# A two-layer graph network: splitting the second layer's messages into bf16 parts on VectorE or in PSUM

### What is the reference?

```python
def _L1_gnn_ref(feat, coeff, W, h_bias, loop_weight, src, dst, etypes):
    seg = dst * R + etypes
    msgs = feat[src]
    agg_rel = jax.ops.segment_sum(msgs, seg, num_segments=N * R)
    agg_rel = agg_rel.reshape(N, R, F)
    agg = jnp.einsum('nrf,rb->nbf', agg_rel, coeff).reshape(N, B * F)
    h = agg @ W.reshape(B * F, O)
    h = h + h_bias
    h = h + feat @ loop_weight
    return jax.nn.relu(h)
...
h = jnp.maximum(_layernorm(x, axis=-1), 0.0)
x = x + _L1_gnn_ref(h, L1_gnn_coeff, L1_gnn_W, L1_gnn_h_bias, L1_gnn_loop_weight, src, dst, edge_type_32)
```

### What does the change do?

The split of the second layer's messages is made by other engines. Before, ScalarE rounds `p_out` to the high part, TensorE adds minus identity times that part to `p_out`, ScalarE rounds the remainder to the middle part, TensorE takes that off in the same way, and ScalarE rounds what is left to the low part. After, VectorE writes `p_out` less the high part to SBUF (`rest1`), ScalarE rounds that to the middle part, and VectorE writes the difference as the low part (`last_part1`). ScalarE's middle part moves behind its copies of the turned rows, and its third rounding goes. The next messages wait for the remainder to be read and no longer for all parts.

```diff
@@ ScalarE, layer1
                 a.activation(msg_hi[b][:, :, 0:D], message, ACT.Copy).then_inc(msg_hi_ready, 1)
-                act.wait_ge(hi_taken, s + 1)
-                a.activation(msg_mid[b][:, :, :], message, ACT.Copy).then_inc(msg_mid_ready, 1)
                 if has(s, 2):
                     copy_turned1(s + 2, b)
-                act.wait_ge(mid_taken, s + 1)
-                a.activation(msg_lo[b][:, :, :], message, ACT.Copy).then_inc(parts_ready, 1)
+                act.wait_ge(msg_rest_ready, RS + s + 1)
+                a.activation(msg_mid[b][:, :, :], msg1[b][:, :, :], ACT.Copy).then_inc(msg_mid_ready, 1)
@@ TensorE, messages1
                 pe.wait_ge(g_ready, s + 1)
-                wait(pe, parts_ready, RS + s)
+                wait(pe, msg_rest_ready, RS + s)
...
-            def take_off(ready, part, signal, s, b):
-                pe.wait_ge(ready, RS + s + 1)
-                mm(p_out[:, 0:TG * D].rearrange("p (u f) -> p u f", f=D), minus[:, :], part[b][:, :, 0:D],
-                   start=False, stop=(part is msg_mid), skip_group_check=True).then_inc(signal, 1)
@@ TensorE, layer1
                     unit_steps(0, o, regs)
-                if has(s, 0):
-                    take_off(msg_hi_ready, msg_hi, hi_taken, s, b)
                 if has(s, 2):
                     turn1(s + 2, b, i + 1)
                 if has(s, -1):
                     unit_steps(1, o, regs)
-                if has(s, 0):
-                    take_off(msg_mid_ready, msg_mid, mid_taken, s, b)
                 if has(s, 2):
                     coefficients(s + 2, b)
@@ VectorE
+            def rest1(s, b):
+                dve.wait_ge(msg_hi_ready, RS + s + 1)
+                v.tensor_tensor(msg1[b][:, :, :], p_out[:, 0:TG * D].rearrange("p (u f) -> p u f", f=D),
+                                msg_hi[b][:, :, 0:D], ALU.subtract).then_inc(msg_rest_ready, 1)
+
+            def last_part1(s, b):
+                dve.wait_ge(msg_mid_ready, RS + s + 1)
+                v.tensor_tensor(msg_lo[b][:, :, :], msg1[b][:, :, :], msg_mid[b][:, :, :], ALU.subtract).then_inc(parts_ready, 1)
+
             def layer1(s, b, i):
...
                 if has(s, -1):
                     unit_steps(s - 1, 0, regs)
+                if has(s, 0):
+                    rest1(s, b)
                 if has(s, 2):
                     types(s + 2, b, i + 1)
                 if has(s, -1):
                     unit_steps(s - 1, 1, regs)
+                if has(s, 0):
+                    last_part1(s, b)
```

More of the change, by code:

```diff
@@ L75, in gnn_kernel @@
         zero16 = sb("zero16", [P, R * W], F16)
-        minus = sb("minus_ident", [P, P], BF16)
         iota512 = sb("iota512", [P, GN], F16)
@@ L287, in gnn_kernel @@
         x1_stored = [sem(f"x1_stored{b}") for b in range(4)]
-        hi_taken = sem("hi_taken_off")
-        mid_taken = sem("mid_taken_off")
         hot1_ready = sem("second_hot_ready")
@@ L903, in messages1 @@
                         m = mm(p_out[:, u * D:(u + 1) * D], G[b][:, q, u * P:(u + 1) * P], wpair[:, q, :],
-                               start=(u == 0 and q == 0), stop=False, skip_group_check=True)
+                               start=(u == 0 and q == 0), stop=(u == TG - 1 and q == QB - 1), skip_group_check=True)
                 m.then_inc(made_msg, 1)
-            def take_off(ready, part, signal, s, b):
-                pe.wait_ge(ready, RS + s + 1)
-                mm(p_out[:, 0:TG * D].rearrange("p (u f) -> p u f", f=D), minus[:, :], part[b][:, :, 0:D],
-                   start=False, stop=(part is msg_mid), skip_group_check=True).then_inc(signal, 1)
             def unit_steps(h, b, regs):
@@ L984, in _ @@
             v.memset(one_column[:, P - 1:P], 1.0)
-            v.tensor_scalar(minus[:, :], diff[:, :], 0.0, -1.0, ALU.is_equal, ALU.mult)
             v.memset(ones16[:, :], 1.0)
```

### Where does the old version spend its time?

One profiled execution on the slowest core, in us unless ns is written; L12 is line 12 of the kernel. 1 busy time (PEld: TensorE's weight loads), 2 busy tenths in 40 slices (PEclk: granted clock), 3 DMA queues, 4 the chain that ended last, 5 costly groups with the idle time before them and its releaser, 6 DMA issues.

```text
span 2864.3 us, 72990 instructions
## 1 busy us (share of the span) xinstructions
PE 2110.9 (74%) x22421; PEld 1662.5 (58%) x22422; DVE 1788.2 (62%) x4178; ACT 1008.1 (35%) x1975; POOL 1385.7 (48%) x1341
## 2 busy tenths in 40 slices
PE   4566655257677777777779889988988888888880
PEld 1334443146556555556645567777777777777770
DVE  6889875256666666666678855555555555555545
ACT  1228874234444444444434432222221212111110
POOL 5778887766666656666322234433333333333200
PEclk7777776577877888877865659999888989888875
DMA  5222222261111111111045531111111111111019
GB/s 214 35 33 39 36 36 37 20 205 22 22 22 22 22 21 22 22 22 22 12 131 165 165 103 35 35 34 34 29 32 27 28 27 29 28 26 28 26 36 328
DMA packets 150472, 159.56 MB, mean 56 GB/s; under 512 B 41370, under 2 KB 117290, under 8 KB 150410
## 3 DMA queue, kind: packets, MB, share of 16 engines
q1 hardware_dynamic: 82632, 90.92, 10.1%
q0 software_dynamic: 52608, 42.08, 9.7%
q10 hardware_dynamic: 15170, 25.85, 2.4%
HBM read 103.83 MB, written 54.91 MB: 55 GB/s over the span
## 4 chain that ended last, share of the span: by engine, by line
PE 44%; issue 17%; DVE 14%; POOL 10%; DVEq 7%; DMA 6%; ACT 2%; SPq 0%; POOLq 0%; ACTq 0%
PE p_out L903 13%; PE p_sum L926 11%; PE p_sum L838 8%; POOL rows L527 5%; POOL message_sums L538 4%; PE coefficients L894 4%; DMA node_table<-message_sums 2%; PE p_out L872 2%; PE p_out L876 2%; DVE edge_stats L1144 2%; DVEq L1308 2%; DVEq L1384 1%; DVE weighted L1318 1%; DVE node_table L1165 1%; DVE node_table L1308 1%
## 5 line engine op out<-in xcount | busy, mean ns | idle before, releaser
L571 POOL DMA_INDIRECT rows<-h_rows,gather_rows x392 | 369.9, 944 | 695.3 <-PE p_tr L887 588.9
L527 POOL DMA_INDIRECT rows<-in_x,sorted_gather_rows x576 | 556.9, 967 | 307.5 <-issue 158.6
L838 PE MATMUL p_sum<-msg_hi,weighted 128*128 128x65 bf16 x2704 | 414.1, 224 | 218.1 <-DVE node_table L1308 170.1
L926 PE MATMUL p_sum<-msg_hi,same 128*128 128x64 bf16 x2344 | 363.7, 212 | 122.5 <-issue 82.5
L838 PEld LDWEIGHTS p_sum<-msg_hi,weighted 128*128 x2704 | 301.2, 112 | 253.0 <-issue 248.2
L838 PE MATMUL p_sum<-msg_mid,weighted 128*128 128x64 bf16 x2704 | 414.8, 222 | 0.0
L838 PE MATMUL p_sum<-msg_lo,weighted 128*128 128x64 bf16 x2704 | 414.0, 219 | 0.0
L903 PEld LDWEIGHTS p_out<-wpair,weighted 128*128 128x128 f32 x3136 | 391.0, 203 | 18.5 <-issue 6.2
L903 PE MATMUL p_out<-wpair,weighted 128*128 128x64 f32 x3136 | 385.2, 284 | 0.6 <-ACT msg_lo L711 0.6
L1378 DVE TENSOR_TENSOR weighted<-coefficients,hT 128x2048 f32<-128x2048 f32 x98 | 224.6, 2292 | 250.4 <-PE coefficients L894 250.4
L926 PE MATMUL p_sum<-msg_mid,same 128*128 128x64 bf16 x2344 | 362.0, 207 | 0.0
(11 more groups left out here) (204 smaller groups left out, 3848.0 us busy)
## 6 DMA issues: line engine op xcount, KB each, us to landing
segment_types<-in_edge_type SPq DMA_DIRECT2D x97, 192.0 KB
message_sums<-weighted ACTq DMA_DIRECT2D x13, 980.0 KB, 16.2
node_table<-message_sums SPq DMA_DIRECT2D x6, 2080.0 KB
x_rows<-weighted SPq DMA_DIRECT2D x48, 256.0 KB
h_rows<-hb SPq DMA_DIRECT2D x48, 256.0 KB
weighted<-x_rows SPq DMA_DIRECT2D x48, 256.0 KB
out<-weighted ACTq DMA_DIRECT2D x48, 256.0 KB
rows<-in_x,sorted_gather_rows POOLq DMA_INDIRECT x576
```

The source lines that it names most:

```text
L527: pool.indirect_dma_start(out=rows[b][:, u, e, :], out_offset=None, in_=x[:, :], in_offset=bass.IndirectOffsetOnAxis(ap=place, axis=0)).th ...
L571: pool.indirect_dma_start(out=rows1[b][:, u, :], out_offset=None, in_=h1_dram[:, :], in_offset=bass.IndirectOffsetOnAxis(ap=gidx[:, 0, t:t ...
L838: m = mm(step_sum[:, ds(half, 1), r, 0:w].rearrange("p k w -> p (k w)"), hot[:, ds(half, 1), at:at + P].rearrange("p k n -> p (k n)"), par ...
L926: m = mm(step1[:, ds(half, 1), r, :].rearrange("p k w -> p (k w)"), hot1[:, ds(half, 1), at:at + P].rearrange("p k n -> p (k n)"), part[b] ...
```

### How fast was the old version?

| what | value |
|---|---|
| median of 3 runs | 2869.07 us (2865.93 to 2870.97) |
| the profiled execution | 2866.13 us, span 2864.3 us |
| busy share of the span: PE, DVE, ACT, POOL | 74%, 62%, 35%, 48% |
| second layer's edge stage | about 1,700 to 2,790 us, 98 segments |
| 1700 to 1800 us: PE, DVE, ACT busy; granted clock | 93.43, 50.11, 25.12 us; 0.89 |
| 2200 to 2300 us: the same | 88.07, 52.89, 20.45 us; 0.90 |
| 2600 to 2700 us: the same | 86.67, 52.12, 18.57 us; 0.85 |

### What was predicted before the run?

It took TensorE and the chain of waits through it to bound the second layer's edge stage. 54 us gained less 19 us (VectorE's first subtraction, lower clock) made 35 us less: 2,834 us, range 2,812 to 2,861 us.

### Faster or slower?

Run time went up by 3.5%.

The change makes the kernel slower. The median is 2973.32 us (2948.29 to 2981.93, 4 runs) against 2870.02 us before; the ratio is 1.0351, 95% interval 1.0322 to 1.0379. The profiled execution has a span of 2968.7 us against 2864.3 us.

A forecast was written before the change was run, and what follows sets the result against it.

The forecast's parts named there:

- TensorE bounds the stage: Second layer's edge stage, about 1,700 to 2,790 us: TensorE busy 87 to 93%, the chain of waits nearly unbroken through it.
- The two products go, and that gives at most 54 us: Second layer's edge stage: TensorE's products with minus identity leave the chain, some 0.55 us a segment over 98 segments.
- 5 us for a lower granted clock as TensorE pauses less: Second layer's edge stage: with fewer pauses TensorE gets a lower granted clock, a loss of 5 us.
- The first subtraction uses up the slack of 0.78 us and costs 10 to 15 us: Ahead of types and comparisons for the second half's first step: TensorE sometimes waits for VectorE, 0.1 to 0.15 us a segment.
- The second subtraction is free: It falls where VectorE waits 243.5 us in 97 places for the coefficients, so it was counted as costing nothing.
- The way to a slower kernel is VectorE held by the last subtraction, 2,898 us: VectorE, held until ScalarE's middle part, delays weighing and comparisons: 0.85 us a segment against 0.55 gained; slower had chance 0.08.

### Why was the prediction wrong?

Forecast was 2,834 us, faster by 35 us; measured was 2973 us, slower by 103 us. The main cause is TensorE's granted clock. In the second layer's edge stage its mean fell from 0.90 to 0.75, so that some 594 instead of 216 us ran at 1.2 GHz; the message products went from a mean of 284 to 316 ns, the coefficients from 419 to 508 ns. TensorE was busy 81 us longer in this stage although 62 us of its work had been taken away, and its idle time rose by 24 us only.

What let the clock fall is in large part that the two products with minus identity are gone, which streamed 256 columns each in the stretch between messages and coefficients. In the changed kernel two products of 256 columns in their places, which nobody reads, brought 2973 down to 2927 us and the clock from 0.75 up to 0.84; with 16 columns in place of 256 the time was 2997 us and the clock 0.75. The old products taken out alone, with nothing added on any engine, made the kernel slower, by 34 us going by the two shorter of its four times (a ratio of 1.0117) and by 66 us going by the median of all four (2936.8 us); with the two unread products put in there it took 2872.5 us, the same as before within the interval.

The second cause is VectorE's new work on the chain of waits. Added to the kernel before, with the products kept, it cost 26 us; in the changed kernel with unread products, 57 us over the kernel before were left. Taken alone, the missing products make 34 to 66 us and the subtractions 26 us, together 60 to 92 of the 103 us. The rest comes only when both are changed. That the waits for VectorE then lower the clock further fits the numbers (0.84 with the subtractions and the unread products, 0.89 with the unread products alone), but no run takes this joint part by itself.

The Trainium skill, in "TensorE: Matmul & The Clock Gate", section "What's actually happening", says that the default state is throttled and activity releases the throttle. This case agrees: in the changed kernel the stage's mean clock was 0.75 without the unread columns and 0.84 with them, though TensorE's busy share was 87% without and 86% with them.

Point by point:

- "TensorE bounds the stage": right. The whole difference is its busy time (81 us) and its idle time (24 us).
- "The two products go, and that gives at most 54 us": this is the step that failed, in size and then in sign. The chain of waits gave them 0.55 us a segment. Where the clock was full with and without them, a segment without them was only 0.13 us shorter (standard error 0.01; 20 segments), some 13 us over 98 segments. The length of a piece on the chain was taken for its worth. And their removal as a whole cost 34 to 66 us, through the clock: two unread products in their places took the loss away.
- "5 us for a lower granted clock as TensorE pauses less": the clock did fall, but not for this reason, and by far more. TensorE did not pause less: its idle time in the stage rose from 125 to 149 us. The rise of the time at half clock from 216 to 594 us was most of the result, and the forecast had it as its smallest term; no row stood behind the 5 us, and no run shows such a term.
- "The first subtraction uses up the slack of 0.78 us and costs 10 to 15 us": that VectorE would now hold up TensorE was right, the size too small. Waits of TensorE for VectorE rose from 37 to 78 us, of which 11 us were new idle time ahead of the steps, and with the products kept the two subtractions cost 26 us. The 0.78 us came from a segment whose first half has two steps. Where VectorE's work for the first half is done before the messages end, it now stands until ScalarE's high part is there (78.8 us in 38 places, up to 5.0 us), and only then come subtraction, types, comparisons and addition, on which TensorE waits. Before, nothing of VectorE's stood behind ScalarE's high part.
- "The second subtraction is free": not measured alone. VectorE waited 70.4 us for the middle part, but its wait for the coefficients shrank from 243.5 to 163.2 us.
- "The way to a slower kernel is VectorE held by the last subtraction, 2,898 us": that slower was possible was right, the cause was not this one. With the products kept, VectorE's two subtractions came to 2896.6 us together, which is near that figure by luck, since it was worked out with the products gone and the clock unchanged. The other 77 us did not come from VectorE alone.

What stays open: which of VectorE's two subtractions makes up the 26 to 57 us, how the joint part divides, what the new order of ScalarE's work costs, and why the kernel with the products left out scatters over 66 us.

### What carries over to other kernels?

Before taking products off TensorE, look at the granted clock of the stretch and at the segments that already ran at half clock: where it wavers (0.90 here, with some 216 us at half clock), columns streamed can be worth more than their own time, as they were here, and a kernel can get slower by losing them. Price a removal at both clock levels, and test it cheaply by putting an unread product of the same columns in the place. When a piece of an engine's work gets a new input, see what it stands ahead of: here VectorE's wait for ScalarE's high part (78.8 us) was passed on to the comparisons and additions behind it. And read idle time in all, not the waits for one engine: those rose by 41 us ahead of the steps, the idle time there by 11 us.

### What was not expected of the hardware?

Two products of 256 columns, some 0.6 us of a segment of 11 us, moved the mean granted clock of the changed kernel's stage from 0.75 to 0.84, and 16 columns in the same instructions did not move it (0.75). The clock fell although TensorE was busy for 87% of the stage and its longest idle stretch, of whatever cause, was 1.6 us. The same kernel with the products left out ran between 2887.41 and 2953.61 us, at whole-span clocks of 0.748 to 0.777, where seven runs of the kernel before lay within 9 us at 0.790 to 0.800.
